# Gated cross attention and FFN on one core: the second layer norm's rows transposed by DMA instead of TensorE in blocks 3 to 8

**Trace summary.** The page is one execution under the profiler, slowest core; times in us unless marked ns, Lnnn a source line. Parts: engine busy times, 40 slices in busy tenths (PEclk is TensorE's granted clock), DMA queues, the critical chain, the costliest instruction groups (busy, mean ns, idle before and its releaser), DMA issues.

```text
span 189.6 us, 3387 instructions
## 1 busy us (share of the span) xinstructions
PE 174.2 (92%) x1166; PEld 119.4 (63%) x1166; DVE 120.5 (64%) x322; ACT 117.6 (62%) x254; POOL 95.4 (50%) x226
## 2 busy tenths in 40 slices
PE   6999757896879999999999999999999999999990
PEld 2679446775746677666866586668656843774480
DVE  1879978384966776477647764764677852664331
ACT  3273564963698677785958595859587248605620
POOL 1044047637468638454774475437546664614540
PEclk9999999999999999999999999999999999999999
DMA  6999999310001000200020002000200020002003
GB/s 190 360 346 404 404 411 420 143 46 13 0 0 59 0 2 3 111 0 0 3 111 0 0 5 112 0 2 3 111 0 0 3 111 0 0 0 111 3 0 114
DMA packets 5953, 17.07 MB, mean 90 GB/s; under 512 B 688, under 2 KB 1712, under 8 KB 5936
## 3 DMA queue, kind: packets, MB, share of 16 engines
q1 hardware_dynamic: 5488, 16.19, 22.4%
q10 hardware_dynamic: 448, 0.66, 1.0%
HBM read 12.65 MB, written 4.19 MB: 89 GB/s over the span
## 4 chain that ended last, share of the span: by engine, by line
PE 65%; ACT 8%; issue 7%; DVE 7%; POOL 6%; DMA 4%; SPq 1%; POOLq 0%; DVEq 0%
PE out_ps L817 18%; PE gate_ps L804 18%; PE up_ps L804 17%; PE att_ps L760 4%; DMA xT<-in_x_T 4%; PE att_ps L789 3%; PE att_ps L777 3%; ACT xn L270 2%; ACT probs L257 2%; ACT hhi L288 1%; DVE h L594 1%; ACT L257 1%; ACT silu L282 1%; PE att_ps L767 1%; DVE stats L493 1%
## 5 line engine op out<-in xcount | busy, mean ns | idle before, releaser
L398 POOL TENSOR_TENSOR hlo<-h,hhi 128x512 f16<-128x512 f32 (+1 forms) x54 | 56.6, 1050 | 62.1 <-ACT hhi L288 62.1
L594 DVE SCALAR_TENSOR_TENSOR h<-up_ps,silu 128x512 f32<-128x512 f32 (+1 forms) x54 | 34.0, 630 | 39.9 <-ACT silu L282 39.7
L282 ACT ACTIVATE silu<-gate_ps 128x512 f32<-128x512 f32 (+1 forms) x54 | 29.4, 546 | 25.6 <-PE up_ps L804 25.6
L288 ACT CAST hhi<-h 128x512 f16<-128x512 f32 (+1 forms) x54 | 30.8, 571 | 20.7 <-DVE h L594 20.7
L817 PE MATMUL out_ps<-wd_T,hhi 128*128 128x256 f16 x180 | 40.2, 273 | 0.7 <-POOL hlo L398 0.7
L817 PE MATMUL out_ps<-wd_T,hlo 128*128 128x256 f16 x180 | 40.2, 273 | 0.0
L804 PE MATMUL gate_ps<-xhi,wg_T 128*128 128x512 f16 (+1 forms) x108 | 29.7, 355 | 6.3 <-DVE h L594 5.3
L804 PE MATMUL gate_ps<-xlo,wg_T 128*128 128x512 f16 (+1 forms) x108 | 29.9, 356 | 0.2
L804 PE MATMUL up_ps<-xlo,wu_T 128*128 128x512 f16 (+1 forms) x108 | 29.6, 355 | 0.0
L804 PE MATMUL up_ps<-xhi,wu_T 128*128 128x512 f16 (+1 forms) x108 | 29.5, 355 | 0.0
L817 PEld LDWEIGHTS out_ps<-wd_T,hhi 128*128 128x128 f16 x180 | 17.6, 98 | 3.6 <-POOL hlo L398 1.5
(11 more groups left out here) (129 smaller groups left out, 242.4 us busy)
## 6 DMA issues: line engine op xcount, KB each, us to landing
xs<-in_x SPq DMA_DIRECT2D x7, 512.0 KB, 13.5
xT<-in_x_T SPq DMA_DIRECT2D x7, 512.0 KB, 14.3
out_y<-y_sb SPq DMA_DIRECT2D x6, 512.0 KB, 2.6
wg_int<-in_w_gate SPq DMA_DIRECT2D x1, 768.0 KB, 18.0
wu_int<-in_w_up SPq DMA_DIRECT2D x1, 768.0 KB, 19.4
wd_int<-in_w_down SPq DMA_DIRECT2D x1, 768.0 KB, 17.7
xs<-in_x SPq DMA_DIRECT2D x2, 256.0 KB, 4.9
xT<-in_x_T SPq DMA_DIRECT2D x2, 256.0 KB, 6.7
```

Of the source, the lines that this page charges most:

```text
L282: nc.scalar.activation(silu[:, c % 2, 0:n], gate_ps[c % 2][:, 0:n], ACT.Silu, scale=1.0 / (LN_SCALE * QUANT)).then_inc(gate_free, 1)
L288: nc.scalar.copy(hhi[:, c, 0:n], h32[:, c, 0:n]).then_inc(hhi_ready, 1)
L398: nc.gpsimd.tensor_tensor(hlo[:, c, 0:n], h32[:, c, 0:n], hhi[:, c, 0:n], ALU.subtract).then_inc(hlo_ready, 1)
L594: v.scalar_tensor_tensor(out=h32[:, c, 0:n], in0=up_ps[c % 2][:, 0:n], scalar=H_SCALE / (LN_SCALE * QUANT), in1=silu[:, c % 2, 0:n], op0=A ...
```

**Old kernel.**

- median of 3 runs: 191.19 us (190.75 to 191.27)
- the profiled execution's own time: 191.4 us
- its span in the trace: 189.6 us
- TensorE matmuls: busy 174.2 us, 92%
- VectorE: busy 120.5 us, 64%
- ScalarE: busy 117.6 us, 62%
- GpSimd: busy 95.4 us, 50%
- DMA engines: 17.07 MB, nearly all of the loads in the first 50 us
- chain that ended last: TensorE 65%, ScalarE 8%, VectorE 7%, GpSimd 6%
- granted TensorE clock: full in all 40 slices

**Computes.**

```python
x = x + tanh(g_xattn[0]) * xattn(layernorm(x), ctx, W, b)
x = x + tanh(g_ffn[0]) * ffn(layernorm(x), w_gate, w_up, w_down)

def xattn(ix, iother, W, b):
    ex, eother = ix @ W.T + b, iother @ W.T + b
    align = softmax(einsum('bld,bmd->blm', ex, eother), axis=-1)
    return einsum('blm,bmd->bld', align, iother)

def ffn(x, w_gate, w_up, w_down):          # weights / 127
    gate, up = einsum('bsd,hd->bsh', x, wg), einsum('bsd,hd->bsh', x, wu)
    return einsum('bsh,dh->bsd', silu(gate) * up, wd)
```

**Patch.** For blocks 3 to 8 the eight TensorE transposes of a block are left out. ScalarE casts the normalised rows, still with rows on the partitions, to f16 in one pass (`row_hi`), VectorE writes the rest in one pass (`row_lo`), and the sync engine issues one transposing DMA for each into `xhi` and `xlo`, which now hold two blocks. ScalarE's pass stands two products earlier in its order, VectorE's one product earlier, and the store of a block's result stands behind the two transposing DMAs of the block two further on. The weight check's three reductions move one or two places. Blocks 0 to 2 go through TensorE as before, with the new layout of `xhi` and `xlo`.

```diff
--- before.py
+++ after.py
@@ -23,6 +23,8 @@
 
 BLOCK_TILES = (2, 2, 4, 4, 4, 4, 4, 4, 4)
 MAX_TILES = 4
+
+MOVED_FROM = 3
 BLOCK = MAX_TILES * P
 
 
@@ -102,8 +104,11 @@
         prob_rcp = sb("prob_rcp", [P, 2, MAX_TILES], F32)
         attn_coef = sb("attn_coef", [P, 2, MAX_TILES], F32)
         probs_T = sb("probs_T", [2 * M, BLOCK], F32R)
-        xhi = sb("xhi", [P, DC, BLOCK], F16)
-        xlo = sb("xlo", [P, DC, BLOCK], F16)
+
+        row_hi = sb("row_hi", [P, MAX_TILES * D], F16)
+        row_lo = sb("row_lo", [P, MAX_TILES * D], F16)
+        xhi = sb("xhi", [P, 2, MAX_TILES, DC, P], F16)
+        xlo = sb("xlo", [P, 2, MAX_TILES, DC, P], F16)
         silu = sb("silu", [P, 2, BLOCK], F32)
         h32 = sb("h32", [P, HC, BLOCK], F32)
         hhi = sb("hhi", [P, HC, BLOCK], F16)
@@ -152,6 +157,8 @@
         pt_done, pt_copied = sem("pt_done"), sem("pt_copied")
         pv_done, x1_ready, xn2_ready = sem("pv_done"), sem("x1_ready"), sem("xn2_ready")
         t2_done, xhi_ready, xlo_ready = sem("t2_done"), sem("xhi_ready"), sem("xlo_ready")
+        row_hi_ready, row_lo_ready = sem("row_hi_ready"), sem("row_lo_ready")
+        hi_moved, lo_moved = sem("hi_moved"), sem("lo_moved")
         gu_done, hhi_ready, hlo_ready, down_done = sem("gu_done"), sem("hhi_ready"), sem("hlo_ready"), sem("down_done")
         abs_done, wide_col, wide_sum, flag_set = sem("abs_done"), sem("wide_col"), sem("wide_sum"), sem("flag_set")
         wf_ready, gen_bn, gen_xn = sem("wf_ready"), sem("gen_bn"), sem("gen_xn")
@@ -227,7 +234,20 @@
                 sp.dma_start(out[bass.ds(FIRST[k] * P * D, BLOCK_TILES[k] * P * D)].rearrange("(p f) -> p f", p=P)[:, lo * D:hi * D],
                              y_sb[:, k % 2, lo * D:hi * D]).then_inc(y_free[k % 2], 16)
 
+            def move_rows(a):
+                at = a - MOVED_FROM + 1
+
+                sp.wait_ge(gu_done, 6 * (a - 1))
+                sp.wait_ge(row_hi_ready, at)
+                sp.dma_start(xhi[:, a % 2].rearrange("p j c t -> p (j c) t"), row_hi[:],
+                             transpose=True).then_inc(hi_moved, 16)
+                sp.wait_ge(row_lo_ready, at)
+                sp.dma_start(xlo[:, a % 2].rearrange("p j c t -> p (j c) t"), row_lo[:],
+                             transpose=True).then_inc(lo_moved, 16)
+
             for k in range(NB - 1):
+                if k + 2 >= MOVED_FROM and k + 2 < NB:
+                    move_rows(k + 2)
                 store_y(k, 0, BLOCK_TILES[k])
             for j in range(BLOCK_TILES[LAST]):
                 store_y(LAST, j, j + 1)
@@ -266,15 +286,25 @@
             def normalise(a, j):
                 if j == 0:
                     act.wait_ge(pool_math, POOL_LN_OPS * a)
+
+                    if a > MOVED_FROM:
+                        act.wait_ge(row_lo_ready, a - MOVED_FROM)
                 if j < BLOCK_TILES[a]:
                     nc.scalar.activation(xn2[:, j], x_tile(FIRST[a] + j), ACT.Identity, bias=shift[:, 1, j:j + 1],
                                          scale=rsqrt[:, 2, 1, j:j + 1]).then_inc(xn2_ready, 1)
 
             def x_high(a):
+                if a >= MOVED_FROM:
+                    act.wait_ge(xn2_ready, FIRST[a + 1])
+
+                    if a > MOVED_FROM:
+                        act.wait_ge(hi_moved, 16 * (a - MOVED_FROM))
+                    nc.scalar.mul(row_hi[:], xn2[:].rearrange("p j d -> p (j d)"), LN_SCALE).then_inc(row_hi_ready, 1)
+                    return
                 w = BLOCK_TILES[a] * P
                 for n, c in enumerate(T2_ORDER):
                     act.wait_ge(t2_done, 2 * a + n + 1)
-                    nc.scalar.mul(xhi[:, c, 0:w], att_ps[c][:, 0:w], LN_SCALE).then_inc(xhi_ready, 1)
+                    nc.scalar.mul(xhi[:, a % 2, 0:BLOCK_TILES[a], c], att_ps[c][:, 0:w].rearrange("p (j t) -> p j t", t=P), LN_SCALE).then_inc(xhi_ready, 1)
 
             def silu_gate(k, c):
                 n = BLOCK_TILES[k] * P
@@ -361,10 +391,12 @@
                 if next1:
                     normalise(k + 1, 3)
                 h_high(k, 3)
+                if next1 and k + 1 >= MOVED_FROM:
+                    x_high(k + 1)
                 silu_gate(k, 4)
                 h_high(k, 4)
                 silu_gate(k, 5)
-                if next1:
+                if k + 1 < MOVED_FROM:
                     x_high(k + 1)
                 h_high(k, 5)
                 if next3:
@@ -582,10 +614,19 @@
                 last.then_inc(bn2_done, 1)
 
             def x_low(a):
-                w = BLOCK_TILES[a] * P
+                if a >= MOVED_FROM:
+                    dve.wait_ge(row_hi_ready, a - MOVED_FROM + 1)
+
+                    if a > MOVED_FROM:
+                        dve.wait_ge(lo_moved, 16 * (a - MOVED_FROM))
+                    v.scalar_tensor_tensor(out=row_lo[:], in0=xn2[:].rearrange("p j d -> p (j d)"), scalar=LN_SCALE,
+                                           in1=row_hi[:], op0=ALU.mult, op1=ALU.subtract).then_inc(row_lo_ready, 1)
+                    return
+                w, js = BLOCK_TILES[a] * P, slice(0, BLOCK_TILES[a])
                 for n, c in enumerate(T2_ORDER):
                     dve.wait_ge(xhi_ready, 2 * a + n + 1)
-                    v.scalar_tensor_tensor(out=xlo[:, c, 0:w], in0=att_ps[c][:, 0:w], scalar=LN_SCALE, in1=xhi[:, c, 0:w],
+                    v.scalar_tensor_tensor(out=xlo[:, a % 2, js, c], in0=att_ps[c][:, 0:w].rearrange("p (j t) -> p j t", t=P),
+                                           scalar=LN_SCALE, in1=xhi[:, a % 2, js, c],
                                            op0=ALU.mult, op1=ALU.subtract).then_inc(xlo_ready, 1)
 
             def h_of(k, c):
@@ -704,22 +745,20 @@
                 if next3:
                     row_max(k + 3)
                 h_of(k, 4)
+                if next1 and k + 1 >= MOVED_FROM:
+                    x_low(k + 1)
                 if next4:
                     norm_stats1(k + 4, tiles=(0, 1))
-                elif k == LAST - 2:
-                    largest_weight(0)
                 h_of(k, 5)
-                if next1:
+                if k + 1 < MOVED_FROM:
                     x_low(k + 1)
-                else:
+                elif not next1:
                     dve.wait_ge(wide_sum, 1)
                     v.tensor_copy(wide_flag[:], att_ps[0][0:1, 0:1]).then_inc(flag_set, 1)
                 if next4:
                     norm_stats1(k + 4, tiles=(2, 3))
-                elif k == LAST - 2:
-                    largest_weight(1)
-                elif k == LAST - 1:
-                    largest_weight(2)
+                elif k < LAST:
+                    largest_weight(k - LAST + 3)
                 if next3:
                     split_probs(k + 3)
             add_ffn(LAST)
@@ -763,6 +802,9 @@
 
             def transpose_probs(a, bank=att_ps[1]):
                 pe.wait_ge(plo_ready, a + 1)
+
+                if a > 2:
+                    pe.wait_ge(x1_ready, FIRST[a] // 2)
                 for j in range(BLOCK_TILES[a]):
                     last = nc.tensor.transpose(bank[:, j * P:(j + 1) * P],
                                                probs_hl[:, soft_half(a), soft_at(a) + j].rearrange("p h m -> p (h m)").bitcast(F32),
@@ -797,11 +839,13 @@
                 for n, half in enumerate((xhi, xlo)):
                     for w_T, bank in ((wg_T, gate_ps[c % 2]), (wu_T, up_ps[c % 2])):
                         for i, d in enumerate(T2_ORDER):
-                            if c == 0 and w_T is wg_T:
+                            if c == 0 and w_T is wg_T and k >= MOVED_FROM:
+                                pe.wait_ge((hi_moved, lo_moved)[n], 16 * (k - MOVED_FROM + 1))
+                            elif c == 0 and w_T is wg_T:
                                 pe.wait_ge((xhi_ready, xlo_ready)[n], 2 * k + i + 1)
                             if k == 0 and c == 0 and n == 0 and i == 0:
                                 pe.wait_ge(wg16_ready, 1) if w_T is wg_T else pe.wait_ge(wu16_ready, DC)
-                            last = mm(bank[:, 0:w], w_T[:, d, c * P:(c + 1) * P], half[:, d, 0:w],
+                            last = mm(bank[:, 0:w].rearrange("p (j t) -> p j t", t=P), w_T[:, d, c * P:(c + 1) * P], half[:, k % 2, 0:BLOCK_TILES[k], d],
                                       start=(n == 0 and i == 0), stop=(n == 1 and i == DC - 1))
                 last.then_inc(gu_done, 1)
 
@@ -921,9 +965,9 @@
                 gate_up(k, 4)
                 gate_up(k, 5)
                 if next1:
-                    if next2:
+                    if k + 1 < MOVED_FROM:
                         pe.wait_ge(x1_ready, FIRST[k + 3] // 2)
-                    t2(k + 1)
+                        t2(k + 1)
                     for c in range(HC):
                         down(k, c)
                 else:
```

**Forecast.** The prediction took TensorE alone to bound the steady blocks: 191.2 us less 6 x 0.87 = 5.2 us gives 186.0 us, if both halves are in SBUF in time. It forecast 186.1 us, range 185.0 to 191.0.

**Effect.** Run time went down by 2.9%.

| | before | after |
|---|---|---|
| median of 4 runs | 190.97 us (190.52 to 191.27) | 185.66 us (185.27 to 185.71) |
| profiled execution's own time | 191.4 us | 185.27 us |
| its span | 189.6 us | 183.4 us |
| TensorE matmuls, busy | 174.2 us, 1,166 | 170.5 us, 1,118 |
| GpSimd, busy | 95.4 us | 97.0 us |

The ratio is 0.9705, with a 95% interval of 0.9678 to 0.9733: 5.3 us less. The spans of the two profiled executions differ by more, 6.2 us.

A forecast was written before the change was run, and what follows sets the result against it.

The forecast's parts named there:

- the sum: Whole kernel: six TensorE pieces of 0.87 us, 5.2 us, off 191.2 us gives 186.0 us, if both halves arrive in time.
- TensorE sets the time, and a piece taken out of it is all gain: Steady blocks: only TensorE sets the time; eight transposes, 0.87 us, leave each of blocks 3 to 8, with nothing replacing them.
- The transfers are hidden: Transposing DMAs: high half has 7.1 us, low half 5.2; hidden unless costing over about twice a plain transfer of double size.
- the remark that transfers of 4 us each would cost nothing: Two transposing transfers in a row, 4 us each, would still end at 133.5 us, when TensorE asks for the low half.
- When the rows are ready: ScalarE's and VectorE's passes, old trace's time: high rows there near 125.5 us, low rows near 128.3 us.
- ScalarE's one pass over the rows fits in "before the next gate product needs ScalarE": ScalarE, free after 124.38 us: one pass over 1,024 columns, about 1.08 us, ends before the next gate product needs it.
- The rival that the prediction named: Transposing transfers take 8 us each, ending 8 us after the need in six blocks: about 234 us; slower had chance 0.23.

**Why the prediction was right, and where it was not.**

The prediction said 186.1 us, on a sum of 191.2 - 6 x 0.87 = 186.0 us; the kernel took 185.66 us. The main cause is the one named: TensorE sets the pace of the steady blocks, and the change takes six pieces of 0.87 us, one for each of blocks 3 to 8, out of its chain. With the unread transposes put back into the changed kernel it took 191.59 us, against 191.22 us for the kernel before; with one f32 product of 0.86 us per block in their place TensorE ended at 184.96 us, against 184.90 us before the change and 180.46 us after. But that the sum came out so near is partly luck: two misses went opposite ways.

- **TensorE sets the time, and a piece taken out of it is all gain: right in the blocks it was read from.** Up to the start of block 6's down products the lead grows by 0.87 us a block, to 4.36 us.
- **The transfers are hidden: right, with less room in the last blocks than in the one it was read from.** The prediction could bound them only from a plain 512 KB store (2.6 us) and gave the high half 7.1 us and the low one 5.2 us. A transposing transfer of 256 KB took 3.1 us from issue to landing (median). In block 5 the high half had 7.1 us and the low half 5.2, as forecast, and they landed 3.6 and 2.1 us ahead of the need. In blocks 6 and 7 the low half had 4.4 us and landed 1.3 us ahead, so the remark that transfers of 4 us each would cost nothing does not hold there: two in a row from 141.52 us would end at 149.5, behind the need at 148.21. When each transfer was issued twice the kernel took 186.89 us, 1.2 us more, and all of it was lost after block 6's down products had begun. The Trainium skill, in "Advanced Engine Details and Errata", section "X-Bar Transpose (TRN2)", says that transposing transfers are as fast as plain ones. The trace of the changed kernel does not bear this out: 256 KB transposed land in 3.1 us, 512 KB plain in 2.9 us, and while a transposing transfer ran the DMA engines moved about 210 GB/s, against about 400 GB/s in the plain store right behind it (143 to 149 us).
- **When the rows are ready: right.** High rows near 125.5 us and low rows near 128.3 us were forecast, in the old trace's time. In the new one, which is 2.62 us ahead there, they are ready at 122.71 and 125.55 us, which is 125.33 and 128.17 in the old trace's time.
- **ScalarE's one pass over the rows fits in "before the next gate product needs ScalarE": the step that failed.** It was read in block 5, where TensorE computes attention scores (1.73 us) between two products and ScalarE has time. Blocks 6 and 7 have no scores left to compute. There ScalarE's 1.05 us pass delays its activations, the last low half of the hidden rows comes late, and TensorE's last down products start 0.4 us late in each of the two blocks. So TensorE's last product ends 4.44 us earlier and not 5.2. With the pass one activation later in these two blocks alone the wait was gone, the two steps were 0.40 and 0.39 us shorter, and the kernel took 185.02 us.
- **A gain that the sum left out: the end.** From TensorE's last product to the end of the span it took 4.7 us before and 2.9 us after. In the kernel before, the third of the last four store issues took 2.25 us instead of 0.45, beside a 16 KB instruction transfer. Putting as many transposes as were removed into two early blocks brought the long end back (4.45 us, issue 1.97 us); putting back only the time, with a quarter of the instructions, did not (2.94 us, issue 0.45 us, 189.66 us in all). TensorE ended within 0.11 us of the same moment in these two and in the kernel before (184.85, 184.96 and 184.90 us). So the end hangs on how many instructions TensorE's program has, and not on when TensorE is done; by which mechanism, no run shows. By the medians this part is 191.2 - 189.66 = 1.5 us of the gain, by the spans 189.6 - 187.9 = 1.7 us.

Together, by the spans: 6 x 0.87 = 5.2, less 0.8, and 1.8 of the end, make 6.2 us. By the medians it was 5.3 us: the profiled execution of before took longer than each of the four in its median (191.4 us beside 190.52 to 191.27), and that of after was the fastest of its four. So the parts are known for one pair of executions, and their sum is 0.9 us above the gain in the medians.

The rival that the prediction named, transposing transfers of 8 us each and a kernel of 234 us, was a matter of one unknown size; it was 3.1 us.

**What to carry to other kernels.**

A piece on the engine that sets the pace can be priced at its length in the chain, but count in how many blocks the neighbours have the slack that one block shows: blocks without one of the stages are shorter, and a pass that is free in the others stands in the chain there. Work moved to DMA is free if its landing, not its issue, is ahead of the need in the shortest block. And when a change takes instructions away, look at what follows the last product in both traces: the end of a kernel can get shorter or longer by more than a block's gain with the number of instructions alone.

**What the runs showed of the hardware.**

- A transposing DMA of 128x1024 f16 kept the sync engine busy for 1.24 us; a plain store of 512 KB took it 0.58 us right behind two of them (both in the changed kernel's block 5) and 0.33 us in the kernel before, where none went ahead of it. Issued twice, the two copies land about 1.3 us apart, which is 256 KB at the 210 GB/s or so that the trace shows during a transposing transfer; during a plain store it shows about 400 GB/s. The twelve transposing DMAs brought 12,671 packets more (18,624 less 5,953), about 1,056 each, so about 248 bytes a packet.
- The late store issue at the end came in all three kernels that ran TensorE's full count of instructions (2.25, 2.14 and 1.97 us) and in none of the four with fewer (0.45 us in each). The Trainium skill, in "Runtime: NRT & Kernel Launch", section "Instruction fetch mechanics", says that engines are refilled in blocks of 16 KB and that a branch taken to a place outside the loaded blocks has to wait for a fetch. The traces agree as far as they go: one 16 KB instruction transfer begins 0.3 to 0.4 us after TensorE's last product in those three, where its program branches over a part that isn't run, and none does in the other four. Which engine that transfer is for, no row says. Why a store issue of the sync engine takes as long as that is not shown by any run; that the two belong together is shown only by their coming and going together.
- From 46 to 48 us TensorE was busy for 0.29 us only, and towards the end of this the granted clock fell to 1.2 GHz (0.50 in the stretch from 48 to 50 us, 1.00 again from 51 us) in the changed kernel's profiled execution. In that of the kernel before TensorE was as idle (0.22 us) and the clock stayed at 2.4 GHz, and so it did with each transfer issued twice (0.26 us); what decides, these traces don't show. The transposes for block 2 started 1.2 us later by it (51.00 against 49.83 us), and by block 2's down products it was made up: they start 0.87 us earlier, as they should with block 3's transposes gone.
